# The opening of a three-layer kernel: constant matmuls on TensorE, and a new order of work on ScalarE, VectorE and GpSimd

## The edit

TensorE runs 20 matmuls of 256 columns on constants, into a bank that the values overwrite, before it waits for the value weights. VectorE takes one of the two remainders of the value weights' second half from GpSimd, between the row statistics, and the fourth row norm from ScalarE. ScalarE evacuates the first four value results and takes the root before it splits the query weights; its last two evacuations move behind the first key split. The first half of the query projection waits for seven remainders of the rows rather than eight.

```diff
+WARM = 20
@@ GpSimd
-            for n, q in enumerate((1, 0)):
-                cs = slice(q * 512, q * 512 + 512)
-                e.wait_ge(s("wv_hi"), n + 3)
-                e.wait_ge(s("wv_lo"), 2)
-                e.tensor_tensor(WVL[:, 1, cs], RA[0][:, DM + q * 512:DM + q * 512 + 512], WVH[:, 1, cs].bitcast(f32),
-                                ALU.subtract).then_inc((s("wv_lp"), free_a[0])[n], 1)
+            e.wait_ge(s("wv_hi"), 4)
+            e.wait_ge(s("wv_lo"), 2)
+            e.tensor_tensor(WVL[:, 1, 0:512], RA[0][:, DM:DM + 512], WVH[:, 1, 0:512].bitcast(f32),
+                            ALU.subtract).then_inc(free_a[0], 1)
             for q, at in enumerate((slice(0, WQA * P), slice(WQA * P, STRIP))):
                 if q == 0:
-                    e.wait_ge(s("xn"), 2)
+                    e.wait_ge(s("xn"), 3)
@@ VectorE
             row_stats(e, 0)
             row_stats(e, 1)
+            e.wait_ge(s("wv_hi"), 3)
+            e.tensor_tensor(WVL[:, 1, 512:DM], RA[0][:, DM + 512:2 * DM], WVH[:, 1, 512:DM].bitcast(f32),
+                            ALU.subtract).then_inc(s("wv_lo"), 1)
             row_stats(e, 2)
             row_stats(e, 3)
             row_scale(e)
             row_norm(0)
             row_norm(2)
+            row_norm(3)
@@ ScalarE
+            for n in range(4):
+                v_evac(n)
+            root(e, col(2), col(3))
             for q, at in enumerate((slice(0, WQA * P), slice(WQA * P, STRIP))):
                 ...
-            v_evac(0)
-            root(e, col(2), col(3))
-            for n in range(1, 4):
-                v_evac(n)
             row_norm(1)
+            xt_evac(0)
             v_evac(4)
+            xt_evac(1)
             v_evac(5)
-            row_norm(3)
-            xt_evac(0)
-            xt_evac(1)
-            v_evac(6)
             xt_evac(2)
-            v_evac(7)
             xt_evac(3)
@@
             k_split(0)
+            v_evac(6)
+            v_evac(7)
             absum(1, slice(4, 5), 16)
@@ TensorE
-                e.wait_ge(s(("xn", "xn_a")[t % 2]), t // 2 + 1)
+                e.wait_ge(s("xn_a" if t == 1 else "xn"), (1, 1, 2, 3)[t])
@@
+            e.wait_ge(s("const"), 11)
+            for n in range(WARM):
+                e.matmul(bank[1][:, 0:2 * P], IDB[:, :], MASK[:, :], start=True, stop=True)
             values_first(0)
             values_first(1)
             e.wait_ge(s("ct_lo"), 2)
-            e.wait_ge(s("wv_lp"), 1)
+            e.wait_ge(s("wv_lo"), 3)
@@
-                    e.wait_ge(s("xt_lo"), 2 * NT)
+                    e.wait_ge(s("xt_lo"), 2 * NT - 1)
@@
             project_first(0)
+            e.wait_ge(s("xt_lo"), 2 * NT)
             project_rest(0)
```

More of the change, by code:

```diff
@@ L275, in program @@
                   "x_in0", "x_in1", "x_in2", "x_in3", "ctx_in", "ctx_in2", "norm_in",
-                  "xn", "xn_a", "wv_lp", "wq_pe", "xt_pe", "xt_hi", "xt_lo", "ct_hi", "ct_lo", "wv_hi", "wv_lo", "v_pe", "v_ev", "wv_in",
+                  "xn", "xn_a", "wq_pe", "xt_pe", "xt_hi", "xt_lo", "ct_hi", "ct_lo", "wv_hi", "wv_lo", "v_pe", "v_ev", "wv_in",
                   "wq_hi", "wq_a", "q_pe", "k_pe", "q_hi", "q_lo", "k_hi", "k_lo", "vp_hi", "vp_lo", "s_pe",
```

## What the kernel has to compute

```python
def _layernorm(x, axis=-1, eps=1e-05):
    m = jnp.mean(x, axis=axis, keepdims=True)
    v = jnp.var(x, axis=axis, keepdims=True)
    return (x - m) / jnp.sqrt(v + eps)

def _L0_xattn_ref(q, latent_kv, Wq, Wkv_expand, Wout):
    ...
    qp = q @ Wq.T
    kv = latent_kv @ Wkv_expand.T
    k, v = jnp.split(kv, 2, axis=-1)
    ...
    scores = jnp.einsum('bhqd,bhkd->bhqk', qh, kh) * inv_sqrt_d
    causal = jnp.tril(jnp.ones((sq, sk), dtype=bool))
    scores = jnp.where(causal, scores, jnp.finfo(scores.dtype).min)
    attn = jax.nn.softmax(scores, axis=-1)
    out = jnp.einsum('bhqk,bhkd->bhqd', attn, vh)
    ...
    return out @ Wout.T

x = x + _L0_xattn_ref(_layernorm(x, axis=-1), ctx_512, L0_xattn_Wq, L0_xattn_Wkv_expand, L0_xattn_Wout)
x = x + _L0_attn_ref(_layernorm(x, axis=-1), ...)   # ternary weights, scaled by the mean of their absolute values
x = x + _L0_ffn_ref(_layernorm(x, axis=-1), ...)    # two of eight experts for each row, and a shared one
```

## Baseline

| | |
|---|---|
| time, median of 3 runs (lowest to highest) | 651.5 us (650.0 to 652.21) |
| time of the profiled execution | 651.04 us |
| its span | 648.9 us |
| PE busy | 614.7 us, 95% |
| DVE busy | 527.8 us, 81% |
| ACT busy | 424.2 us, 65% |
| POOL busy | 147.7 us, 23% |
| mean granted TensorE clock | 0.989 |

### Profiler output for the unedited kernel

How to read it: one execution, slowest core, us unless ns; L and a number is a source line. 1 busy time by engine, 2 the same in 40 slices (tenths; PEclk the granted TensorE clock), 3 DMA queues, 4 the chain that set the end, 5 groups by cost and what they waited for, 6 DMA issues and landing times.

```text
span 648.9 us, 10501 instructions
## 1 busy us (share of the span) xinstructions
PE 614.7 (95%) x3604; PEld 477.7 (74%) x3605; DVE 527.8 (81%) x897; ACT 424.2 (65%) x559; POOL 147.7 (23%) x146
## 2 busy tenths in 40 slices
PE   5889999998999999969999997999999999999996
PEld 4678888886887444434557886988989889898875
DVE  5778888888587779989899558697897978979687
ACT  3988888779655969976465355376493663946530
POOL 3263446425000333427900220000000000000041
PEclk9999999999999999989999997999999999999999
DMA  8967776765236998835999556775967859678347
GB/s 329 398 271 300 299 299 234 299 259 194 98 134 253 419 384 319 331 130 201 417 377 381 194 221 232 279 310 211 375 233 277 328 209 361 227 282 342 129 152 277
DMA packets 31068, 177.87 MB, mean 274 GB/s; under 512 B 4064, under 2 KB 4064, under 8 KB 14784
## 3 DMA queue, kind: packets, MB, share of 16 engines
q1 hardware_dynamic: 25536, 158.64, 63.5%
q0 software_dynamic: 5504, 18.88, 7.7%
HBM read 154.30 MB, written 23.20 MB: 274 GB/s over the span
## 4 chain that ended last, share of the span: by engine, by line
PE 39%; DVE 23%; ACT 17%; issue 14%; DMA 3%; DVEq 2%; SPq 1%; ACTq 0%
PE BK L305 9%; PE BK L2025 9%; DVE WL L1005 7%; ACT PR L1364 5%; PE BK L2028 3%; PE BK L1771 3%; PE BK L1872 3%; ACT WH L1549 2%; PE BK L311 2%; ACT RA L1337 2%; PE BK L317 2%; PE BK L312 2%; DMA RA<-wbit 2%; DMA RX<-wqk 2%; DVE BH L887 1%
## 5 line engine op out<-in xcount | busy, mean ns | idle before, releaser
L2025 PE MATMUL BK<-EX,WH 128*128 128x320 f32 x512 | 136.2, 348 | 3.6 <-DVE EX L1030 3.2
L2028 PE MATMUL BK<-EX,WL 128*128 128x160 f32 x448 | 106.8, 238 | 0.0
L2025 PEld LDWEIGHTS BK<-EX,WH 128*128 128x128 f32 x512 | 94.2, 192 | 6.1 <-issue 3.5
L1005 DVE TENSOR_TENSOR WL<-RA,WH 128x2048 fp32r<-128x2048 f32 x40 | 89.3, 2288 | 9.6 <-ACT WH L1549 9.4
L2028 PEld LDWEIGHTS BK<-EX,WL 128*128 128x128 f32 x448 | 87.0, 194 | 0.3
L1549 ACT ACTIVATE WH<-RA 128x2048 fp32r<-128x2048 f32 x40 | 73.7, 1912 | 2.4 <-PE BK L1872 2.3
L682 POOL DMA_INDIRECT GA<-rows,SLOT x4 | 4.9, 1231 | 246.6 <-DVE WL L1005 245.7
L650 POOL TENSOR_TENSOR HB<-HB,ND (+2 forms) x28 | 31.2, 1129 | 104.8 <-DVE BH L887 104.1
L1434 ACT ACTIVATE RA<-RA,RT 128x2048 int16<-128x2048 f32 x22 | 44.2, 2020 | 9.8 <-DMA RA<-wbit 6.6
L1005 DVE TENSOR_TENSOR WL<-RC,WH 128x2048 fp32r<-128x2048 f32 x20 | 45.0, 2287 | 0.6 <-ACT WH L1549 0.6
L1826 PE MATMUL BK<-TG,XQ 128*128 128x512 bf16 x192 | 42.4, 379 | 0.1
(11 more groups left out here) (306 smaller groups left out, 1571.5 us busy)
## 6 DMA issues: line engine op xcount, KB each, us to landing
RA<-wbit SPq DMA_DIRECT2D x54, 1024.0 KB, 6.4
RA<-wmoe SPq DMA_DIRECT2D x40, 1024.0 KB, 6.5
RC<-wmoe SPq DMA_DIRECT2D x20, 1024.0 KB, 7.6
rows<-ZERO POOLq DMA_DIRECT2D x40, 256.0 KB, 12.7
XG<-rows SPq DMA_DIRECT2D x10, 512.0 KB, 3.6
rows<-YS SPq DMA_DIRECT2D x9, 512.0 KB, 6.1
RA<-wqk SPq DMA_DIRECT2D x7, 640.0 KB, 7.8
RA<-wo SPq DMA_DIRECT2D x4, 1024.0 KB, 7.3
```

What stands on the lines that cost most here:

```text
L1005: e.tensor_tensor(WL[m][:, q * RAW:q * RAW + RAW], RC[j][:, :], WH[m][:, q * RAW:q * RAW + RAW].bitcast(f32), ALU.subtract)\
L2025: mm = e.matmul(bank[GBK[f]][:, 0:2 * R], WH[m][:, at], EX[:, k, :, :].rearrange("p a b -> p (a b)"), start=k == 0, stop=k == KD - 1)
L2028: e.matmul(bank[GBK[f]][:, 0:R], WL[m][:, at], EX[:, k, 0, :], start=False, stop=False)
```

## Timing with the edit

New time over old: 0.9958, so close to no change.

| | before | changed |
|---|---|---|
| time, median of 8 runs (lowest to highest) | 650.33 us (649.37 to 652.21) | 648.03 us (646.98 to 648.88) |
| ratio to the kernel before, 95% interval | 1 | 0.9958 (0.9947 to 0.9968) |
| span of the profiled execution | 648.9 us | 646.6 us |
| first norm on VectorE starts (XN) | 18.59 us | 18.32 us |
| query projection starts | 27.81 us | 25.46 us |

The ratio is estimated from all executions of both kernels; it is not the quotient of the two medians. The whole difference arises in the opening. The projection starts 2.35 us earlier, the exponentials 2.35 us earlier, and behind them the two executions take the same time to 0.05 us.

The account below looks back on a forecast made before the run. The prediction took a chain of waits, not one engine, as the bound: query-weight transfer until 15.4 us, then ScalarE until the projection. Terms of 1.1, 1.13 and 1.0 us, stated sum 3.1 us, gave 648.4 us, range 646.2 to 650.6 us.

Parts of the forecast that it names:

- a lead of 3.1 us: Opening, up to the query projection: stated sum of the gains, projection near 24.7 us, first exponentials shifted alike.
- The terms of 1.1, 1.13 and 1.0 us: Opening: earlier root 1.1 us, row norm 3 off ScalarE 1.13 us, two evacuations behind the key split 1.0 us.
- Where the time comes from: Opening chain up to the query projection gets shorter; an earlier start of the attention stage should be kept to the end.
- The relief of ScalarE: ScalarE ahead of the projection: row norm 3 leaves, 1.13 us; two evacuations move behind the key split, 1.0 us.
- The seventh remainder: First half of the query projection: needing seven of eight remainders is worth little more.
- Warming and the root: Value matmuls on TensorE: twelve lose about 1.8 us; root near 16.1 instead of 17.26 us, 1.1 us gained.
- The raw weights: Ahead of the first exponentials: raw weights summed there have landed by then, so exponentials shift like the projection.
- The other side: Granted clock: a second slice at 7 tenths costs about 4.9 us, time 653.4 us; slower by over 0.3%: chance 0.05.
- the predicted 24.7 us: Start of the query projection: near 24.7 us after the 3.1 us sum, from 27.81 us before.

## Looking back

### Why the prediction came close in time and missed in its terms

The forecast was 648.4 us, and 648.03 us was measured. The sum behind it was a lead of 3.1 us; 2.35 us came out in the traces and 2.3 us in the medians. That the time came closer than the sum is luck: the kernel before measured 650.33 us in 8 runs, not the 651.5 us of the first three, and this more than made up for a lead that was 0.8 us too large. Within the lead errors offset each other as well: the wait for seven remainders, put near nothing, gave 0.60 us, while the root and the relief of ScalarE gave less than their terms. (The terms of 1.1, 1.13 and 1.0 us add up to 3.2 us, and 648.4 and 4.9 us to 653.3 us, not to the 3.1 and 653.4 us stated.)

**Where the time comes from, right.** The gain was placed in the opening, between the root and the query projection, and it was said that the attention stage keeps a lead. It does: from the first exponentials to the end the spans take 611.0 us before and 611.05 us after.

**The main cause.** Taking one row norm and two evacuations out of ScalarE's way ahead of the projection, with the first splits of the rows moved up, is the largest part. With this alone in the kernel before, the time from the first norm on VectorE to the projection fell from 9.22 to 8.02 us, by 1.20 us, and the ratio of times was 0.9970; among executions at the same mean granted clock, 0.991 or more, the median fell by 1.35 us. The second part is the wait for seven remainders of the rows instead of eight: with eight put back, that time rose from 7.14 to 7.74 us. These two are 1.8 of the 2.35 us. Of the rest, 0.28 us lie between the first norm and the first split, where TensorE ended the value matmuls earlier, and 0.27 us ahead of the first norm, which is less than two executions of the changed kernel differ by there (0.36 us); neither is pinned to an edit by a run, and none moved the root alone.

**The relief of ScalarE, mis-sized.** The prediction added up the durations that leave ScalarE (1.13 us for the norm, 1.0 us for the two evacuations) to 2.1 us. Measured: 1.20 us. The durations came off ScalarE, but then ScalarE waited 0.56 us for TensorE's transposes, and its last split came only 1.43 us earlier, counted from the first norm. Behind it the last four remainders on VectorE, 2.50 us in a row, took over as the end of the path and took back another 0.23 us. The prediction had said that the remainders wait for ScalarE anyway; that was so only in the kernel before.

**The seventh remainder, wrong.** It was called worth little. It is worth 0.60 us, almost exactly one remainder on VectorE (2.49 us for four), because VectorE had become the last engine on the path. Once the projection waits for seven, the chain ends on TensorE, at work until 25.44 us ahead of a projection at 25.46 us.

**Warming and the root, mis-sized.** Twelve value matmuls were to lose 1.8 us, and the root was to come 1.1 us earlier. The root came 0.28 us earlier (16.88 instead of 17.16 us, by the timeline), and in a second execution 0.64 us. The step that failed is that the 20 constant matmuls fill only time in which TensorE waits. They end at 7.6 us, and the first value weights are split at about 6.3 us. Without them the 24 value matmuls run from 6.43 to 13.69 us, with them from 7.59 to 13.63 us, and in a second execution from 7.60 to 13.27 us: of what the higher pace gives, the later start takes all or most. Only where the weights came late did the warming cost nothing: in an execution of the changed kernel with the wait for eight remainders put back it ended at 7.12 us, the weights were split at 7.24 us, and the value matmuls ended at 13.04 us. With 12 constant matmuls the value matmuls start at 6.19 us and the first norm at 17.22 us, 1.1 and 0.74 us earlier than in the two executions of the changed kernel; that is one execution, in which the weights also came a little earlier. Warming alone, in the kernel before, gave a ratio of 0.9996 (0.9982 to 1.001), because there the root stands behind the query weights, which end their split at 16.7 us. The new place of the root frees it from that transfer, but puts it behind the fourth evacuation, which ended at 16.99 us in the changed kernel.

The Trainium skill, "TensorE: Matmul & The Clock Gate", section "Part 1: The HAM clock gate", says that TensorE starts at the lower of its two levels, that activity lifts it, and that the same kernel has more or fewer slow matmuls from one run to the next. The durations of this case agree: the first four value matmuls took 1.85 us in one execution of the changed kernel and 1.46 us in another, against 2.08 us in the kernel before. The profile's granted clock does not show it; it reads 1.00 there.

**The raw weights, wrong beyond a point.** It was said that the raw weights summed ahead of the exponentials have landed by then. With the projection at 25.09 us VectorE already waited 0.38 us for one of them, and with the projection at 24.35 us 0.84 us; the exponentials then started at 35.48 and 35.22 us, against 35.55 us with the projection at 25.46 us. So of 1.1 us more of lead at the projection 0.33 us reaches the exponentials. Had the predicted 24.7 us been met, most of the difference to 25.46 us would have been lost at this load; that is an estimate from these three pairs. The fourth norm on VectorE has a part in it that the prediction did not count: GpSimd waits for it before it frees the buffer of this load, which was issued at 24.12 us in the changed kernel and at 23.65 us before.

**The other side, misread.** The way to a slower time was a second slice at 7 tenths of the granted clock, for 4.9 us. The row of slices already had two reduced slices before, one at 8 and one at 7 tenths. It reads the same after; in a second execution of the changed kernel both read 7, and its span was 646.8 us against 646.6 us. So a second 7 was no new loss of clock: the clock fell in the same two places as before, near 285 to 295 us and 390 to 405 us.

### What to carry to other kernels

Work taken off the engine at the end of a chain is worth its duration only until the next engine's work ends later: ask of each engine on the path, with the edit made, when its last operation ends (here ScalarE gave up 2.1 us and the path 1.2 us, as ScalarE then waited for TensorE and VectorE took over at the end). Look then at what the consumer really needs first: one wait for seven instead of eight results gave half as much again (0.60 us). Matmuls that only warm TensorE stand in its queue like any others; count when the last of them ends against the earliest arrival of the real operands, not the latest. And compare times at the same granted clock where executions differ in it: here the kernel before has a median of 649.65 us at 0.991 or more and of 651.0 us below, 1.35 us apart, about as much as the largest of these edits brings.

### What the runs showed of the hardware

The profile's granted clock does not show the slow start. By windows of the changed kernel (columns: us, busy time and instructions of PE, PEld, DVE, ACT and POOL, PEclk, DMA share, GB/s), the clock reads 1.00, the 2.4 GHz level, both in the stretch in which the matmuls are slow and in the one after it:

```profile
3.00:8.50 5.50, 5.35 (x23) 3.90 (x24) 2.55 (x4) 2.41 (x4) 0.97 (x5) 1.00 0.90 312
8.50:10.00 1.50, 1.50 (x7) 1.20 (x7) 1.47 (x4) 0.00 (x0) 0.00 (x0) 1.00 1.04 426
```

Yet in the first stretch 20 matmuls of 256 columns took 4.45 us, 0.22 us each, and in the second four of 512 columns took 1.07 us with their overlap, about 0.23 us from one to the next (24 of them would take 5.5 us, and took 6.04 us). As long for half the columns is half the pace, which would fit the 1.2 GHz level; no row shows that level here. In this opening the pace has to be read from the matmuls' own durations.

The load of raw weights that came to bound the opening landed at 32.28 us when issued at 23.01 us, and at 32.54 us when issued 0.74 us later, at 23.75 us, both by the chain of waits (the first with 12 constant matmuls in place of 20, the second in a second execution of the changed kernel): the landing moved by 0.26 us. From 20 to 33 us the queues moved 417 GB/s on average in that second execution. This fits an earlier issue that mostly waits behind the loads ahead of it; two executions do not show it.

The time of the whole kernel goes with the mean granted clock. From the first exponentials to the end they took 609.9 to 610.6 us at a mean granted clock of 0.991 or 0.992, and 611.0 to 611.4 us at 0.987 to 0.990, over the eight profiled executions of all the kernels here.
